# A gated layer in two passes over token halves, its outputs held in PSUM, and attention begun with two groups on the first batches

**Profile.** The page is one execution under the profiler, slowest core; times in us unless marked ns, Lnnn a source line. Parts: engine busy times, 40 slices in busy tenths (PEclk is TensorE's granted clock), DMA queues, the critical chain, the costliest instruction groups (busy, mean ns, idle before and its releaser), DMA issues.

```text
span 1059.5 us, 16659 instructions
## 1 busy us (share of the span) xinstructions
PE 973.7 (92%) x5894; PEld 857.5 (81%) x5894; DVE 802.2 (76%) x1785; ACT 417.0 (39%) x1025; POOL 450.3 (43%) x633
## 2 busy tenths in 40 slices
PE   5799949999995689999999999999999999999876
PEld 4677737777774679999999999999999999999655
DVE  5767886855657887787787787787788778787676
ACT  5132265233332434334334434344334433433553
POOL 6965244111104743433443443443443343575552
PEclk9999978999998899999999999999999999999898
DMA  9421101111100301011011011011011010010002
GB/s 351 155 76 48 34 26 60 61 61 61 71 1 28 132 2 60 2 40 61 1 41 60 2 41 60 2 41 61 1 41 55 7 41 26 6 61 31 1 1 80
DMA packets 12043, 52.67 MB, mean 50 GB/s; under 512 B 1712, under 2 KB 2096, under 8 KB 8880
## 3 DMA queue, kind: packets, MB, share of 16 engines
q1 hardware_dynamic: 11952, 51.47, 13.6%
HBM read 49.37 MB, written 2.10 MB: 49 GB/s over the span
## 4 chain that ended last, share of the span: by engine, by line
PE 79%; DVE 11%; POOL 5%; issue 3%; ACT 2%; DMA 0%; DVEq 0%; ACTq 0%; POOLq 0%
PE bank L1172 19%; PE bank L1174 19%; PE bank L1173 19%; PE bank L1277 5%; PE bank L1278 5%; PE bank L1402 4%; PE bank L1442 3%; PE bank L1283 2%; PE bank L1284 2%; DVE stats L796 2%; DVE stats L811 1%; POOL probs L598 1%; DVE xn_lo L832 1%; DVE sq_lo L887 1%; DVE acc L869 1%
## 5 line engine op out<-in xcount | busy, mean ns | idle before, releaser
L598 POOL TENSOR_SCALAR probs<-probs,row_inv 128x128 f32<-128x128 f32 (+1 forms) x256 | 104.3, 429 | 137.1 <-DVE row_inv L1145 137.1
L736 ACT ACTIVATE probs<-probs,neg_max 128x128 f32<-128x128 f32 (+1 forms) x256 | 113.6, 445 | 98.0 <-DVE neg_max L1055 98.0
L557 POOL TENSOR_TENSOR qT<-q_by_cos,q_by_sin 128x512 f32<-128x512 f32 x64 | 82.5, 1289 | 157.4 <-DVE q_by_sin L1026 157.4
L1021 DVE TENSOR_TENSOR q_by_cos<-bank,cos_sin_T 128x512 f32<-128x512 f32 x64 | 44.2, 691 | 66.1 <-PE bank L1174 61.9
L1026 DVE TENSOR_TENSOR q_by_sin<-bank,cos_sin_T 64x512 f32<-64x512 f32 x128 | 88.2, 689 | 4.0
L722 ACT ACTIVATE pT_hi<-bank 128x512 fp32r<-128x512 f32 x96 | 57.3, 598 | 72.6 <-PE bank L1402 72.6
L1047 DVE CUSTOM_DVE_ANT_0 probs<-bank,masks 128x128 f32<-128x128 f32 (+1 forms) x256 | 77.9, 350 | 1.5 <-PE bank L1442 0.5
L1030 DVE TENSOR_TENSOR pT_lo<-bank,pT_hi 128x512 fp32r<-128x512 f32 x96 | 65.4, 682 | 15.3 <-ACT pT_hi L722 12.2
L1172 PE MATMUL bank<-xn_hi,qkv_even_hi 128*128 128x256 f32 x256 | 74.9, 292 | 0.0
L1172 PE MATMUL bank<-xn_hi,qkv_odd_hi 128*128 128x256 f32 x256 | 74.3, 290 | 0.0
L1174 PE MATMUL bank<-xn_hi,qkv_even_lo 128*128 128x256 f32 x256 | 72.3, 282 | 0.0
(11 more groups left out here) (182 smaller groups left out, 3299.7 us busy)
## 6 DMA issues: line engine op xcount, KB each, us to landing
f_raw<-f_w SPq DMA_DIRECT2D x14, 768.0 KB, 4.2
wo_raw<-a_wo SPq DMA_DIRECT2D x8, 1024.0 KB, 5.3
qkv_even_raw<-l_qkv SPq DMA_DIRECT2D x4, 1536.0 KB, 6.3
qkv_odd_raw<-l_qkv SPq DMA_DIRECT2D x4, 1536.0 KB, 6.3
lwo_even_raw<-l_wo SPq DMA_DIRECT2D x4, 1024.0 KB, 5.1
lwo_odd_raw<-l_wo SPq DMA_DIRECT2D x4, 1024.0 KB, 4.9
a_raw<-a_w SPq DMA_DIRECT2D x8, 320.0 KB, 2.9
x<-x_in SPq DMA_DIRECT2D x8, 256.0 KB, 4.3
```

What stands on the lines that cost most here:

```text
L557: nc.gpsimd.tensor_tensor(qT[:, b % 2, :, 2 * j:2 * j + 2, :].rearrange("p t h c -> p h t c"), q_by_cos[:].rearrange("p (h t c) -> p h t c ...
L598: nc.gpsimd.tensor_scalar(probs[:, c], probs[:, c], row_inv[:, j:j + 1], 1.0, ALU.mult, ALU.mult).then_inc(probs_set, 1)
L736: nc.scalar.activation(probs[:, c], probs[:, c], ACT.Exp, bias=neg_max[:, j:j + 1], scale=SCALE, accum_out=row_sum[:, j:j + 1]).then_inc(e ...
```

**Timings so far.**

| what | value |
|---|---|
| time, median of 3 runs | 1064.95 us (1062.59 to 1065.88) |
| profiled execution | 1061.29 us, span 1059.5 us |
| PE busy | 973.7 us, 92% |
| DVE busy | 802.2 us, 76% |
| ACT, POOL busy | 417.0 us, 450.3 us |
| share of PE in the chain that ended last | 79% |
| `hid` (L961), `hid_lo` (L965) on DVE | 749 and 699 ns each, x28 |
| `f_even_hi` (L522) on POOL | 1592 ns each |

**Task.**

```
x = x + ln(linear_attention(ln(x)))            # 8 heads
g = ln(x) @ (gate_t * gate_s).T                # ternary weights, 1792 x 512
u = ln(x) @ (up_t * up_s).T
x = x + ln((silu(g) * u) @ (down_t * down_s).T)
x = x + ln(attention(ln(x)))                   # 4 batches of 256 tokens, 8 groups of 4 heads, window 128
x = x + ln(ln(x) @ dequantized.T + bias)
```

**Patch.** The second layer goes over all 14 slices for the first 512 tokens and then again for the other 512. This makes 28 units of one slice and one half: gate and up take turns in banks 0 to 2, and the down products of a half stay in banks 4 to 7 over 14 units, so that VectorE reads each tile once, times the scales. A slice is loaded and split in each pass, into three buffers. During the first layer each slice is also loaded once and squared by ScalarE; one branch on the sum of all squares stands for the seven. Both normalizations between layers go in pairs of tiles, put in at fixed units. Attention takes groups 0 and 1 on batches 0 and 1 first, then on batches 2 and 3, then the other groups as before; its first weights are split during the second layer. `acc` isn't cleared any more: the first product of a layer overwrites it.

```diff
+UNITS = 2 * FT
+SEQ = [(0, 0), (0, 1), (1, 0), (1, 1), (0, 2), (0, 3), (1, 2), (1, 3)] \
+    + [(g, b) for g in range(2, KV) for b in range(4)]
+QKV_IN_FFN = {4: (0, 0), 8: (0, 1), 10: (0, 2), 13: (0, 3), 17: (1, 0), 19: (1, 1), 23: (1, 2), 25: (1, 3)}
+LWO_IN_FFN = {6: (0, 0), 12: (0, 1), 20: (0, 2), 21: (0, 3)}
+NORM_IN_FFN = {(1, 2): 1, (1, 3): 7, (2, 0): 16, (2, 1): 22}
+def norms_at(i, step):
+    return [kp for kp, first in NORM_IN_FFN.items() if first + step == i]
...
 # SyncE
+            def check_slice(f):
+                if f >= 2:
+                    sync.wait_ge(squares_set, f - 1)
+                sync.dma_start(f_raw[:, f % 2, :], f_w[f, :, :]).then_inc(f_checked[f % 2], 16)
+            def load_slice(q):
+                if q < 2:
+                    sync.wait_ge(squares_set, FT - 1 + q)
+                else:
+                    sync.wait_ge(f_lo_set, q - 1)
+                sync.dma_start(f_raw[:, q % 2, :], f_w[q % FT, :, :]).then_inc(f_loaded[q % 2], 16)
...
 # GpSimd
+            def split_slice(q):
+                pool.wait_ge(f_loaded[q % 2], 16 * (q // 2 + 1))
+                if q >= 3:
+                    pool.wait_ge(f_down, 4 * (q - 2))
+                if q == 2:
+                    pool.wait_ge(a_acc, TILES * KV)
+                nc.gpsimd.tensor_scalar(f_hi[q % 3][:], f_raw[:, q % 2, :], 1.0, 1.0, ALU.mult, ALU.mult)\
+                    .then_inc(f_hi_set, 1)
+            def unit(q):
+                if 1 <= q < UNITS - 1:
+                    split_slice(q + 1)
+                for k, p in norms_at(q, 0):
+                    power_out(k, p)
+                for k, p in norms_at(q, 1):
+                    add_x(k, p)
+                for k, p in norms_at(q, 2):
+                    power_in(k, p)
+                if q in QKV_IN_FFN:
+                    split_qkv(*QKV_IN_FFN[q])
+                if q in LWO_IN_FFN:
+                    split_lwo(*LWO_IN_FFN[q])
...
 # ScalarE, first layer
+            for h in range(KV):
+                head(h)
+                if 2 * h < FT:
+                    square(2 * h)
+                    square(2 * h + 1)
...
 # VectorE
-                    nc.vector.tensor_tensor(acc[:, t, :], bank[4 + t % 4][:, :], acc[:, t, :], ALU.add)\
+            for h in range(KV - 1):
+                head(h)
+            dve.wait_ge(squares_set, FT)
+            nc.vector.tensor_reduce(out=squares_all[:], in_=squares[:], axis=AX.X, op=ALU.add)\
+                .then_inc(squares_added, 1)
+            slice_low(0)
+            head(KV - 1)
...
+            def unit(q):
+                for k, p in norms_at(q, 1):
+                    shift_out(k, p)
+                for k, p in norms_at(q, 2):
+                    stats_in(k, p)
+                for k, p in norms_at(q, 3):
+                    shift_in(k, p)
+                for k, p in norms_at(q, 4):
+                    low_part(k, 2 * p)
+                for k, p in norms_at(q, 5):
+                    low_part(k, 2 * p + 1)
+                if q == FT + 1:
+                    scale_down(0)
+                if 1 <= q < UNITS - 1:
+                    slice_low(q + 1)
+                f, s = q % FT, q % 2
+                dve.wait_ge(silu_set, q + 1)
+                dve.wait_ge(f_up, q + 1)
...
+                nc.vector.scalar_tensor_tensor(out=hid[:, s, :], in0=bank[(2 * q + 1) % 3][:, :],
+                                               scalar=fsc[:, 1, f:f + 1], in1=silu[:, s, :],
+                                               op0=ALU.mult, op1=ALU.mult).then_inc(hid_set, 1)
...
+                for k, p in norms_at(q, 0):
+                    stats_out(k, p)
+                if q in QKV_IN_FFN:
+                    qkv_low(*QKV_IN_FFN[q])
+                if q in LWO_IN_FFN:
+                    lwo_low(*LWO_IN_FFN[q])
...
 # TensorE
+                for t in range(4):
+                    turn(1, t)
+                pe.wait_ge(xn_lo_set, TILES + 4)
+                for q in range(UNITS):
+                    gate_or_up(q, 0)
+                    gate_or_up(q, 1)
+                    if q:
+                        down(q - 1)
+                    for k, p in norms_at(q, 3):
+                        turn(k, 2 * p)
+                    for k, p in norms_at(q, 4):
+                        turn(k, 2 * p + 1)
+                down(UNITS - 1)
...
+            pe.wait_ge(inexact_set, 1)
+            low = pe.value_load(inexact[0:1, 0:1].bitcast(I32))
+            with pe.If(low == 0):
+                second_layer(True)
+            with pe.Else():
+                second_layer(False)
...
+            for u in range(SLOTS + 2):
+                slot(u)
```

More of the change, by code:

```diff
@@ new lines, in place @@
+        def place(name, at, shape, dt=F32):
+            with ExitStack() as part:
+                if at:
+                    sb(part, "below_" + name, [P, at])
+                return sb(part, name, shape, dt)
+        f_raw = place("f_raw", F_AT, [P, 2, F_W], I32)
+        f_hi_at = (F_AT + 2 * F_W, F_AT + 4 * F_W, 0)
+        f_hi = [place(f"f_hi{s}", f_hi_at[s], [P, F_W], F32R) for s in range(3)]
+        f_lo = [place(f"f_lo{s}", f_hi_at[s] + F_W, [P, F_W], F32R) for s in range(3)]
+        silu = place("silu", 3072, [P, 2, HALF])
@@ L355, in _ @@
[L355 to L358, removed]
-            sync.wait_ge(f_acc, TILES)
+            for h in range(2, KV):
+                sync.wait_ge(a_lo_set, h - 1)
+                load_a(h)
+                sync.wait_ge(wo_pairs, h - 1)
+                load_wo(h)
+                for f in (2 * h - 2, 2 * h - 1):
+                    check_slice(f)
+            for q in range(3):
+                load_slice(q)
@@ L379, in _ @@
+            sync.wait_ge(f_down, 4 * UNITS)
+            load_lwo(1)
+            for g in range(2, KV):
+                load_qkv(g)
+                load_lwo(g)
+            sync.wait_ge(q_proj, 2 * (last_slot(KV - 2) + 1))
             for k in range(KT):
@@ new lines, in _ @@
+            for h in range(1, KV):
+                prepare_head(h)
+            for q in range(2):
+                split_slice(q)
+            power_out(1, 0)
+            power_out(1, 1)
+            add_x(1, 0)
+            power_in(1, 0)
+            add_x(1, 1)
+            power_in(1, 1)
+            def unit(q):
[11 more added lines that the diff above has]
+                    split_lwo(*LWO_IN_FFN[q])
@@ L567, in slot @@
+            def slot(u):
+                first, second, third = u < SLOTS, 1 <= u <= SLOTS, u >= 2
+                if u == 2:
+                    power_in(2, 2)
+                if u == 3:
+                    power_in(2, 3)
+                if first:
+                    rotate_q(u, 0)
                     pool.wait_ge(k_sin, u + 1)
@@ L640, in _ @@
-            norm(0)
-            act.wait_ge(early_consts_in, 16 * 3)
-            def head(h, s, first):
-                def mw():
-                    act.wait_ge(mw_done, h + 1)
-                    nc.scalar.activation(mw_hi[:, s, :], bank[2 + s][:, :], ACT.Copy).then_inc(mw_hi_set, 1)
-                if not first:
-                    mw()
+                        high_part(k, t)
+                if k and s < CHUNKS:
+                    norm_out(k, s)
+                if k < 4 and 0 <= s - 1 < CHUNKS:
+                    norm_in(k, s - 1)
@@ L650, in head, with mw @@
+            def mw(h):
+                act.wait_ge(mw_done, h + 1)
+                nc.scalar.activation(mw_hi[:, h % 2, :], bank[2 + h % 2][:, :], ACT.Copy).then_inc(mw_hi_set, 1)
+            def head(h):
+                if h:
+                    mw(h)
                 for j in range(2):
                     c = slice(j * HALF, (j + 1) * HALF)
-                    wait_apart(act, a_proj, 2 * h + j + 1)
-                    if not first:
-                        wait_apart(act, sq_set, 2 * h + j - 1)
@@ L658, in head @@
+                    nc.scalar.activation(reluq[:, c], bank[j][:, :], ACT.Relu, bias=bq[:, h:h + 1])\
                         .then_inc(a_relu, 1)
-                    if first and j == 1:
-                        mw()
+                    if not h and j == 1:
+                        mw(h)
                     act.wait_ge(sq_set, 2 * h + j + 1)
-                    if not first:
+                    if h:
                         act.wait_ge(a_out, 8 * h - 4 + 4 * j)
                     nc.scalar.activation(sq_hi[:, c], sq[:, c], ACT.Copy).then_inc(sq_hi_set, 1)
-            head(0, 0, True)
@@ L667, in _ @@
-            head(1, 1, False)
-            def square_lows(p, odd, first):
-                act.wait_ge(f_lo_set, 6 * (p + 1))
-                if not first:
-                    act.wait_ge(squares_summed, p)
-                not_read = qkv_even_hi[:].rearrange("p (s n) -> p s n", s=2) if first else squares[:]
-                nc.scalar.activation(not_read, f_lo[odd][:, :, :].bitcast(F32), ACT.Square,
-                                     accum_out=lo_squares[:]).then_inc(squares_set, 1)
```

(238 more changed lines are left out.)

1019 lines of the change are left out of this document (426 added, 593 removed).

**Effect.** Change in run time: -0.37%.

The kernel with the change takes 1061.87 us (median of 7 runs, 1057.31 to 1063.2) against 1064.95 us before: a ratio of 0.9963, with a 95% interval of 0.9948 to 0.9979. It is faster by about 3 us, not by 17.

A forecast was written before the change was run, and what follows sets the result against it. TensorE was taken to bound the kernel, so time could only come from the joints. The terms -18 - 4 - 4 + 8 + 2 + 1 = -15, and somewhat more from a higher clock, gave 1048 us, range 1035 to 1061.

The forecast's parts named there:

- the second split: Second layer: each weight slice split twice, 2.05 us of VectorE per unit against 5.6 us of TensorE, so mostly hidden.
- 2 us for each of four normalizations: Second layer: a normalization step holds GpSimd's split of the next slice until the statistics are in, four times, +8 us.
- 4 us off for the branches: Inside the second layer: six of seven branches go, with 4.5 us of issue idle, counted as -4 us.
- 4 us off for the transposes at its start: Start of the second layer: eight transposes of the late tiles, ending in a wait, move behind later units, -4 us.
- The joint behind the layer: From 330 to 390 us: 24 us lost to normalization and lower clock; 6 us stay, about -18 us.
- The 2 us for the first layer: First layer: squares of all 14 slices and the first slice split ahead of the last head cost about +2 us.
- the 1 us for the first four tiles: The first four tiles come no earlier, +1 us.
- 672 matmuls at 0.233 us: Second layer: the 672 matmuls of the branch taken, put at 158 us, stay as they are.
- 34 us on top of 1048: Slower case: the chain outlasts TensorE by 1.2 us in all 28 units, 34 us come back, time about 1078 us.
- The way to slower that was named: Second layer: load, split, low part, hidden product in order on busy queues outlast TensorE's 5.6 us per unit; slower 0.06.

**Why the prediction was wrong.**

**The main cause.** The change won 15.4 us behind the second layer and lost 15.4 us in it and ahead of it. Most of the loss hangs on three VectorE instructions. The layer runs in 28 units, one weight slice and one half of the tokens each, and VectorE makes the low part of a slice one unit ahead. In units 8, 17 and 23 it makes the low part of a piece of the attention weights first, ahead of the normalization's statistics and of the low part of the next slice. TensorE waits 3.4 us at each of them and then goes on at 1.2 GHz for about 3.6 us. With these three instructions one unit later on VectorE, and nothing else changed, the layer took 172.5 us instead of 183.6 us, and the kernel 1048.7 us instead of 1061.87 us. By the ratios to the kernel before, 0.987 and 0.9963, that is 10 us, by the medians 13.

**The step that failed: the price of what is added to the layer.** The prediction said that the second split "mostly hides" and allowed 2 us for each of four normalizations, 8 us, in GpSimd's queue. With 4 us off for the branches and 4 us off for the transposes at its start, the layer was to stay at 171.3 us; it lasts 183.6 us. In place of 8 us the added work cost 18 to 20, as the 4 us for the transposes were about 2 too many. The low parts came late nine times, 14.2 us in sum, 10.2 of it at the three collisions. Behind each long wait eight or nine matmuls took some 3.7 us at 1.2 GHz, where 0.233 us each would make about 2; that is 5 us over the three, and 19 us with the waits, an estimate from these figures. The doubled split does hide: with all normalizations ahead of the passes and behind them, 28 units took 159.5 us with one wait of 0.8 us for a low part. So the sum weighed the normalization and left out what else was put into its units, and it looked at GpSimd's queue, where most of the delay was in VectorE's. The Trainium skill says in "PSUM — Partial Sum Buffer", section "Engine vs sequencer instructions", that the queues of ScalarE, VectorE and GpSimd are strict FIFO. The trace agrees: GpSimd had the slice's high part ready at 220.7 us, and VectorE began its low part at 223.02, behind the piece and the statistics.

**A wait for what isn't read.** The branch taken multiplies with the high parts alone, yet TensorE's wait for the low part stands ahead of both branches. At all nine waits the high part was ready before TensorE ran out of work, at the first long one at 220.7 against 221.4 us. A wait for the high part alone wasn't tried; by these times it would have spared the nine waits, which is an estimate and not shown.

**The price was paid piece by piece, and order alone gave as much as less work.** Moving one of the three pieces took away one 3.4 us wait, left the two others at 3.38 us, and gave 1055.6 us. Moving the pieces into other units, with the same work, gave 1048.91 us. Cutting VectorE's low part of every slice to a third gave 1049.75 us: the six short waits were gone, and three of 2.2 us were still there.

**The joint behind the layer: right mechanism, a size off.** Of 24 us lost there 6 us were to stay, a gain of 18. The stretch up to 420 us fell from 90.0 to 74.6 us, 15.4 us. At attention's pace of 0.143 us per matmul the 459 instructions before are 65.6 us of work and the 439 after 62.8 us, so 24.4 us were lost before and 11.8 us stay lost: a gain of 12.6 us, and the rest is work that is now done elsewhere. The largest single wait left is 5.5 us for the first probabilities. GpSimd's additions to `x` stand ahead of them, but with two of four moved behind them the wait was still 4.8 us and the time 1063.93 us. In the trace two low parts of output weights (2.38 us) and statistics (1.28 us) stand ahead of the reciprocals on VectorE, the same pattern as in the layer; moving those wasn't tried, so this part stays open.

**The smaller terms.** The branches' 4.5 us of idle are gone, as said. The 4 us for the transposes of the late tiles rested on a misreading. The time from 162.4 to 169.4 us in the kernel before was taken for their work and a wait, but eight matmuls of the layer run in it, from 163.80 us on, and TensorE's idle time there is 0.43 and 1.41 us:

```profile
163.80 0.78 PE L1277 MATMUL bank<-xn_hi,f_even_hi 128*128 128x512 f32 x1
...
166.63 1.36 PE L1191 MATMUL bank<-ident,acc 128*128 128x128 f32 x8 [0.43 <-ACT acc L630]
169.41 0.50 PE L1277 MATMUL bank<-xn_hi,f_even_hi 128*128 128x512 f32 x1 [1.41 <-DVE xn_lo L832]
```

The 2 us for the first layer and the 1 us for the first four tiles came out in sum: the first gate product comes 3.1 us later (161.8 against 158.7 us). It came between 159.7 and 162.0 us in kernels with the same work ahead of it. Two figures beside the sum are slips on which the forecast doesn't hang: 672 matmuls at 0.233 us are 156.6 us and not 158, and 34 us on top of 1048 are 1082 and not 1078.

**The way to slower that was named**, a chain of load, split, low part and hidden product that outlasts TensorE's 5.6 us in every unit, was near in kind: the low part came late in nine units, not in 28, for what stood ahead of it.

**What to carry to other kernels.**

Work put into a gap of an in-order queue has to be priced by what stands behind it there, and not by the engine's share of busy time: three instructions of 2.2 us each, in front of the one that the matmuls wait for, cost 10 to 13 us. When several kinds of background work are laid out by unit number, list for each unit and engine what comes ahead of the operand of the next unit, and put that operand first. Look, too, whether the branch that runs reads what it waits for. A wait on TensorE can cost more than its length: behind those of 3.4 us here, the next eight or nine matmuls took about 1.7 us longer each time, as the clock was lower; behind those of 1.1 us none did.

**What the runs showed of the hardware that wasn't expected.**

VectorE's low part of 768 columns takes 0.95 us alone (median) and 2.22 us beside GpSimd's split of a slice (219.21 to 220.69 us). The Trainium skill says in "GPSIMD Engine Reference", section "Specifications", that GpSimd shares its SBUF interfaces with VectorE, with contention for VectorE instructions that have two SBUF inputs, as this one has; the trace agrees. Overlapping them won little: the two ended 2.28 us after the first began (219.21 to 221.49 us), where 0.95 us and 1.48 us one behind the other are 2.43.

TensorE's clock fell to 1.2 GHz behind each wait of 3.4 us, and behind the 2.2 us waits of the kernel with a third of the low part too: 30 us around the first of them have a mean granted clock of 0.94 in both kernels. Behind the 1.1 us waits of the kernel with VectorE's order changed it stayed at 1.00. Busy times in these stretches, of the kernel after, then of the one with a third of the low part:

```profile
212.00:242.00 30.00, 25.91 (x109) 20.46 (x108) 24.26 (x24) 9.99 (x15) 16.67 (x12) 0.94 0.36 130
```

```profile
212.00:242.00 30.00, 27.75 (x117) 22.01 (x116) 21.80 (x26) 9.06 (x14) 13.41 (x11) 0.94 0.47 175
```

And of the one with VectorE's order changed:

```profile
210.00:240.00 30.00, 28.22 (x126) 22.39 (x125) 24.87 (x27) 10.39 (x16) 18.16 (x13) 1.00 0.46 165
```
